# The second sharpening's low halves, made while turning

### Which function is being tuned?

```python
def _adj_from_feats(Xa, W1, W2, W3):
    logits = (Xa @ W1) @ W2 @ (Xa @ W3).T / TAU           # 2048 x 2048
    vals = sort(logits, descending)                       # by row
    k_i = sum(cumsum(softmax(vals)) < 0.9) + 1
    return softmax(logits where among the k_i largest of the row, else -inf)

for s in range(2):                                        # STEPS
    A = _adj_from_feats(Xa, W1, W2, W3)
    Xf = R @ Xf                                           # R: S + I, rows divided by their sums
    Xa = A @ Xa
    Z = Z + (Xf @ U1s[s] + Xa @ U2s[s])
```

### What was edited?

In the second sharpening y_lo is no longer made by VectorE. TensorE multiplies each four-byte 128 x 128 block of y by an identity scaled with 1024 (`id_up`, four bytes) and adds the product of the same block of y_hi with minus the identity (`id_less`, two bytes) in the same bank, which leaves the turned low half in four bytes. A bank of two kilobytes holds four such blocks and not eight, so the low turn takes four rounds in the two banks of before, and ScalarE evicts each round (128 x 512, four bytes to two). Low turns no longer wait for VectorE; y_lo and its twelve plus four passes are gone in this sharpening. The exponentials that overwrite y, and the next y_hi, now wait for the low turns. The first sharpening is left as it is.

```diff
@@ -1126,7 +1127,11 @@
             signs = work[:].bitcast(F8).rearrange("p (g n) -> p g n", g=G)
             unused = work[:].bitcast(F16)
             under = work[:, N // 2:N].rearrange("p (g n) -> p g n", g=G)
-        y_hi, y_lo = (m.sb(f"{n}{tag}", [P, N], F16) for n in ("y_hi", "y_lo"))
+        y_hi = m.sb(f"y_hi{tag}", [P, N], F16)
+        if direct:
+            y_lo = m.sb(f"y_lo{tag}", [P, N], F16)
+        else:
+            id_up, id_less = m.sb(f"id_up{tag}", [P, P]), m.sb(f"id_less{tag}", [P, P], F16)
         yT_hi, yT_lo = m.sb(f"yT_hi{tag}", [P, 2, NT, P], F16), m.sb(f"yT_lo{tag}", [P, NT, P], F16)
         id16 = m.sb(f"id16{tag}", [P, P], F16)
         o32 = m.sb(f"xo{tag}", [P, 1 if direct else 2, D])
@@ -1147,6 +1152,8 @@
         ok, pick = m.sb(f"ok{tag}", [P, G, 8]), m.sb(f"pick{tag}", [P, G, 8])
         lg_ps = m.ps(f"lg_ps{tag}", [P, N])
         tr_ps = [m.ps(f"ytr{tag}{i}", [P, 8, P], F16) for i in range(2)]
+        tr32_ps = [a[:].rearrange("p k n -> p (k n)").bitcast(F32).rearrange("p (k n) -> p k n", n=P) for a in tr_ps]
+        TURNS = 4 if direct else 6
         o_ps, f_ps = m.ps(f"xo_ps{tag}", [P, D]), m.ps(f"f_ps{tag}", [P, FW])
         names = ("lg_mm peak_done exp_done mid_ready act_own act_summed from_done sign_done y_done hi_done lo_done y_tr yT_ev prod "
                  "o_ready ohi olo s_own id_ready worst_ready worst_all")
@@ -1191,7 +1198,7 @@
 
         @block.tensor
         def _(pe):
-            pe.wait_ge(id_ready, 2)
+            pe.wait_ge(id_ready, 2 if direct else 6)
             pe.sem_inc(y_tr, 8)
             pe.sem_inc(prod, 2)
 
@@ -1217,10 +1224,20 @@
                     last.then_inc(f_mm, 1)
 
             def turn(t, s):
+                if s and not direct:
+                    y = rows[:, t // G % 2, t % G, :]
+                    for r in range(4):
+                        pe.wait_ge(yT_ev, TURNS * t + 2 + r + 1)
+                        for k in range(4):
+                            cols = bass.ts(4 * r + k, P)
+                            nc.tensor.matmul(tr32_ps[r % 2][:, k, :], y[:, cols], id_up[:], start=True, stop=False)
+                            last = nc.tensor.matmul(tr32_ps[r % 2][:, k, :], y_hi[:, cols], id_less[:], start=False, stop=True)
+                        last.then_inc(y_tr, 1)
+                    return
                 part = y_lo[:] if s else y_hi[:]
                 pe.wait_ge((hi_done, lo_done)[s], t + 2)
                 for r in range(2):
-                    pe.wait_ge(yT_ev, 4 * t + 2 * s + r + 1)
+                    pe.wait_ge(yT_ev, TURNS * t + 2 * s + r + 1)
                     for k in range(8):
                         last = nc.tensor.transpose(tr_ps[r][:, k, :], part[:, bass.ts(8 * r + k, P)], id16[:])
                     last.then_inc(y_tr, 1)
@@ -1228,7 +1245,7 @@
             def multiply(t):
                 b = t % 2
                 pe.wait_ge(o_ready, t + 4)
-                pe.wait_ge(yT_ev, 4 * t + 4 + 2)
+                pe.wait_ge(yT_ev, TURNS * (t + 1) + 2)
                 for k in range(NT):
                     for s, (a, x) in enumerate(((yT_hi[:, b], x_hi), (yT_hi[:, b], x_lo), (yT_lo, x_hi))):
                         last = nc.tensor.matmul(o_ps[:], a[:, k, :], x[:, k, :], start=(k == 0 and s == 0),
@@ -1266,7 +1283,10 @@
                 q, j = t // G, t % G
                 act.wait_ge(peak_done, t + 1)
                 if q >= 2:
-                    act.wait_ge(lo_done, t - 2 * G + 2)
+                    if direct:
+                        act.wait_ge(lo_done, t - 2 * G + 2)
+                    else:
+                        act.wait_ge(y_tr, TURNS * (t - 2 * G + 1) + 8)
                 if direct:
                     nc.scalar.activation(cand[:, q % 2, j, :], lc[:, j, :], ACT.Exp, bias=npeak[:, j:j + 1], scale=LOGIT_SCALE ** -2)
                 nc.scalar.activation(rows[:, q % 2, j, :], lg_ps[:], ACT.Exp, bias=npeak[:, j:j + 1], scale=LOGIT_SCALE ** -2,
@@ -1288,13 +1308,22 @@
 
             def high_part(t):
                 act.wait_ge(y_done, t + 1)
-                act.wait_ge(y_tr, 4 * t + 6)
-                act.wait_ge(lo_done, t + 1)
+                if direct:
+                    act.wait_ge(y_tr, 4 * t + 6)
+                    act.wait_ge(lo_done, t + 1)
+                else:
+                    act.wait_ge(y_tr, TURNS * t + 8)
                 nc.scalar.activation(y_hi[:], rows[:, t // G % 2, t % G, :], ACT.Copy, scale=SPLIT).then_inc(hi_done, 1)
 
             def turned(t, s):
+                if s and not direct:
+                    for r in range(4):
+                        act.wait_ge(y_tr, TURNS * t + 2 + r + 9)
+                        act.wait_ge(prod, t + 2)
+                        nc.scalar.activation(yT_lo[:, 4 * r:4 * r + 4, :], tr32_ps[r % 2], ACT.Copy).then_inc(yT_ev, 1)
+                    return
                 for r in range(2):
-                    act.wait_ge(y_tr, 4 * t + 2 * s + r + 9)
+                    act.wait_ge(y_tr, TURNS * t + 2 * s + r + 9)
                     act.wait_ge(prod, t + 1 + s)
                     nc.scalar.activation((yT_lo if s else yT_hi[:, t % 2])[:, 8 * r:8 * r + 8, :], tr_ps[r][:], ACT.Copy).then_inc(yT_ev, 1)
 
@@ -1438,6 +1467,13 @@
             pool.wait_ge(id_ready, 1)
             nc.gpsimd.affine_select(out=id16[:], in_=id16[:], compare_op=ALU.not_equal, fill=1.0, base=0,
                                     pattern=[[-1, P]], channel_multiplier=1).then_inc(id_ready, 1)
+            if not direct:
+                for n, (to, fill) in enumerate(((id_up, SPLIT), (id_less, -1.0))):
+                    nc.gpsimd.memset(to[:], 0.0).then_inc(id_ready, 1)
+                    pool.wait_ge(id_ready, 2 * n + 3)
+                    nc.gpsimd.affine_select(out=to[:], in_=to[:], compare_op=ALU.not_equal, fill=fill, base=0,
+                                            pattern=[[-1, P]], channel_multiplier=1).then_inc(id_ready, 1)
+
             def out_low(t):
                 if direct:
                     pool.wait_ge(ohi, t + 3)
@@ -1551,7 +1587,7 @@
                 C = cand[:, q % 2 if direct else 0]
 
                 def before(j):
-                    if q:
+                    if q and direct:
                         low_part(G * (q - 1) + j)
 
                 def following(j):
@@ -1681,7 +1717,7 @@
                 row_max(j)
             for q in range(NG):
                 group(q)
-            for j in range(G):
+            for j in range(G if direct else 0):
                 low_part(G * (NG - 1) + j)
             v.tensor_reduce(worst_row[:], worst[:], AX.X, ALU.max).then_inc(worst_ready, 1)
             dve.wait_ge(worst_all, 1)
```

### What did one profiled run look like?

One profiled execution on the slowest core, in us unless ns is written; L12 is line 12 of the kernel. 1 busy time (PEld: TensorE's weight loads), 2 busy tenths in 40 slices (PEclk: granted clock), 3 DMA queues, 4 the chain that ended last, 5 costly groups with the idle time before them and its releaser, 6 DMA issues. The chain is left out here.

```text
span 2994.4 us, 35039 instructions
## 1 busy us (share of the span) xinstructions
PE 1958.0 (65%) x12099; PEld 1188.5 (40%) x12112; DVE 1803.4 (60%) x3891; ACT 1089.9 (36%) x1276; POOL 492.1 (16%) x298
## 2 busy tenths in 40 slices
PE   3948777778372688988489964363727250197948
PEld 2627677668131334444244443242414120043423
DVE  4538888888455778873021169999999626300142
ACT  1426555656253234543132142544534211310030
POOL 0045666663100021110000000000000004100000
PEclk9979888889696899998799987686959575598958
DMA  5600000000302300000321122010000022301001
GB/s 189 224 29 22 21 21 21 21 21 11 113 25 104 133 25 22 18 22 18 103 85 65 45 46 43 4 22 4 20 3 21 4 106 92 115 1 56 1 0 57
DMA packets 94856, 146.31 MB, mean 49 GB/s; under 512 B 28936, under 2 KB 58504, under 8 KB 91016
## 3 DMA queue, kind: packets, MB, share of 16 engines
q1 hardware_dynamic: 83056, 130.65, 13.1%
q0 software_dynamic: 7232, 12.59, 2.0%
q10 hardware_dynamic: 4448, 1.57, 0.2%
HBM read 89.61 MB, written 55.18 MB: 48 GB/s over the span
## 5 line engine op out<-in xcount | busy, mean ns | idle before, releaser
L566 PE MATMUL acc<-VB,A 128*128 x2048 | 419.7, 269 | 149.6 <-DVE off L549 113.8
L566 PE MATMUL acc<-VB,off 128*128 x2048 | 416.6, 270 | 0.0
L505 ACT ACTIVATE A<-A,d_step 128x1024 bf16<-128x1024 f32 x256 | 277.6, 1160 | 198.8 <-DVE A L547 198.0
L1234 PE MATMUL xo_ps_s<-xs,yT_hi_s 128*128 128x512 f16 x1024 | 315.0, 390 | 7.4 <-ACT xo_s L1309 5.2
L566 PEld LDWEIGHTS acc<-VB,A 128*128 128x128 bf16 x2048 | 219.9, 107 | 183.4 <-issue 158.9
L549 DVE TENSOR_TENSOR off<-AT,A 128x2048 bf16<-128x2048 bf16 x128 | 273.6, 2138 | 4.4
L547 DVE TENSOR_TENSOR A<-A,AT 128x2048 bf16<-128x2048 bf16 x128 | 206.2, 1611 | 106.8 <-PE acc L566 63.3
L1225 PE MATMUL ytr_s<-id_s,y_hi_s 128*128 128x128 f16 x512 | 45.2, 259 | 320.1 <-ACT y_hi_s L1293 320.1
L566 PEld LDWEIGHTS acc<-VB,off 128*128 128x128 bf16 x2048 | 216.8, 106 | 7.1
L1062 PE MATMUL o_ps_l<-g_hi,M 128*128 128x512 f16 x256 | 98.0, 383 | 166.8 <-ACTq L1071 166.8
L1234 PE MATMUL xo_ps_s<-xs,yT_lo_s 128*128 128x512 f16 x512 | 198.6, 388 | 0.0
(11 more groups left out here) (400 smaller groups left out, 3868.2 us busy)
## 6 DMA issues: line engine op xcount, KB each, us to landing
adj_rows<-in_adj SPq DMA_DIRECT2D x16, 1024.0 KB, 5.5
adj<-adj_rows SPq DMA_DIRECT2D x16, 512.0 KB, 2.9
A<-s_rows SPq DMA_DIRECT2D x8, 1024.0 KB, 7.2
sym_rows<-adj SPq DMA_DIRECT2D x16, 512.0 KB, 4.3
enc<-num SPq DMA_DIRECT2D x16, 260.0 KB, 4.8
enc_in<-enc SPq DMA_DIRECT2D x16, 260.0 KB, 2.7
A<-in_x SPq DMA_DIRECT2D x1, 4096.0 KB, 16.4
xs<-in_x SPq DMA_DIRECT2D x1, 4096.0 KB, 16.4
```

Of the source, the lines that this page charges most:

```text
L505: nc.scalar.activation(step[:, k % 2, e, :], s_bc[:, b, half * HALF:(half + 1) * HALF], ACT.Sigmoid, bias=keep["d_step"][:, bass.ds(h * NT ...
L566: last = nc.tensor.matmul(acc[j][:, g, :], side[:, k, e, bass.ts(j, P)], VB[:, h % 2, 4 * i + 2 * k + e, g].rearrange("p k c -> p (k c)"), ...
L1234: last = nc.tensor.matmul(o_ps[:], a[:, k, :], x[:, k, :], start=(k == 0 and s == 0), stop=(k == NT - 1 and s == 2))
```

### What were the times without the change?

| | |
|---|---|
| median of 3 runs | 2990.66 us (2981.99 to 2996.29) |
| the profiled execution's own time | 2996.14 us |
| its span | 2994.4 us |
| mean granted TensorE clock | 0.829 |
| TensorE busy | 1958.0 us (65%) |
| VectorE busy | 1803.4 us (60%) |
| ScalarE busy | 1089.9 us (36%) |
| second sharpening, first full pass of its search to its last low half | 1761.1 to 2415.7 us |
| VectorE busy from 1900 to 2040 us | 135.45 of 140 us |
| TensorE busy from 1900 to 2040 us | 81.14 of 140 us, clock 0.79 |

### Did it help?

Run time went up by 1.2%.

The change made the kernel slower: 3022.71 us median of 4 runs (3016.84 to 3029.94) against 2987.73 us (2981.99 to 2996.29) before, ratio 1.0116, 95% interval 1.0077 to 1.0155, so +35 us (interval +23 to +46).

A forecast was written before the change was run, and what follows sets the result against it. VectorE was taken to set the pace in the first three groups, but TensorE's dearer low turn to delay it: +30 us in two groups, +2 in the next, +27 in the tail, sum +59, 3048 us, range 3010 to 3090.

The forecast's parts named there:

- the low turn's wait for ScalarE's evictions: Second sharpening's searches: four rounds in two banks make the last rounds wait for evictions that ScalarE does after its sums.
- The price of the product: TensorE's low turn: 0.21 us per 128-column record, 0.49 a block with the two-byte product, 7.8 us per tile, 6.8 more.
- The tail: Last four tiles, where VectorE only waits: low turn in series with the multiply, 4 x 6.8 = +27 us.
- The searches: Three groups with output work: about +15 us in each of two with next logits, +2 in the one without.
- the logits stand behind the low turn: TensorE's order in two groups: late logits delay VectorE's row maxima, some 7, 14 and 20 us at the three maxima.
- the removed passes forgive none: VectorE in the searches: the twelve removed passes, 27.5 us, make up for none of the row maxima's lateness.
- The other side: Whole kernel: TensorE's slack hides four-byte products, VectorE gives back 27.5 us, tail costs 8, about 2971 us; faster by over 0.5%: 0.09.

### Why was the prediction right, and where its terms were not?

The forecast was slower, 3048 us in a range of 3010 to 3090; 3022.71 us was measured, +35 where the sum said about +59. The direction held, and so did its main reason, that dearer work on TensorE reaches VectorE through the chain; the terms had the wrong sizes, and one step, the low turn's wait for ScalarE's evictions, is hardly there in the trace. (The stated 3048 is also 2 us short of its own sum, 2990.66 + 59 = 3049.7.)

**The main cause.** The change takes a low-half pass of 2.3 us a tile from VectorE and gives TensorE four-byte products, in a chain that both ScalarE and VectorE wait for. That price is the main cause. The stage of the second sharpening, 680.9 us before and 713.7 after, can be walked through in steps, which add up by construction: removing the passes alone, -22.7 us (a kernel with nothing but that ran at 0.9919 of before); turning in four rounds of four blocks with four evictions at the old price, +23.5 us; the four-byte product, +32.0 us (with one two-byte product in its place the changed kernel ran at 0.9992 of before). Together +32.8. In another order the shares of the smaller two change, and that of the price stays between 31 and 40 us: the kernel before with only its low turns lengthened, by some 62 us in sum where the change lengthened them by some 80, was already 31.2 us slower in this stage (the whole kernel ran at 1.0100 of before, the changed one at 1.0116), and without passes and in two rounds about the same lengthening cost 39.7. The four rounds cost 23.5 us at the old price but at most 15.8 at the new one, most of which is, by estimate, a difference in price; the passes were worth 22.7 us at the old price in two rounds, 14.2 at about the new price in two rounds, and 9.2 at the new price in four. So the price on TensorE is the largest cause in every order, and which of the other two is larger isn't settled.

**The price of the product was overestimated.** The prediction put a 128-column record of a four-byte product at 0.21 us, on a line between 0.1 us (16 columns) and 0.59 us (512 columns), and a block at 0.49 us. The trace shows 0.28 us for the pair of records and 0.055 for the two-byte product: 0.33 us a block, 5.3 us a tile and not 7.8 at full clock (in the first tile of a group, which begins at a granted clock of 0.50, the low turn took 6.2 to 10.2). The 512-column record costs 1.16 ns a column, and the 128-column record 1.09 ns a column: between these two sizes the cost is about proportional, so the 0.1 us of 16 columns reads as a floor under it and not as an offset to be added. The Trainium skill (FP8 and Floating Point Precision, TensorE Precision Notes) has a true four-byte product take four passes through the array; the trace shows two records, together about five times the 0.055 us of a two-byte product of the same columns, more than four passes of that length would take. The Trainium skill (TensorE: Matmul & The Clock Gate, Weight-path perf modes) also says that the fast weight load is not used for four-byte weights; here the weight-load rows of the four-byte blocks have a median of 192 ns, those of two-byte blocks 98 ns.

**The tail: +27 forecast, +7.5 measured.** The prediction set four low turns at +6.8 us each in series. A turn is only +4.4 us (5.3 against 0.9). About 1.0 of that is hidden, because after the change one eviction of 0.60 us follows the end of the turn where before 1.5 us of a pair of 1.94 us did, so tiles take about 3.4 us more (22.5 against 19.1). And the first tile gains: its low half no longer stands behind VectorE's masks (the four passes that leave y in the rows), so its eviction starts 8.8 us and not 12.5 us after the first mask. The sum is three turns of 3.4, one us at the end, less 3.7: 7.5 us.

**The searches: +32 forecast, +25.2 measured.** By group +15, +15 and +2 were forecast and +12.8, +5.7 and +6.6 measured. One part of the chain was right: the logits stand behind the low turn, and VectorE's row maxima behind those (18.0 us of waits where there were none). They came 2.2, 8.0 and 9.4 us late in the search of group 1 and 0.5, 5.7 and 7.1 in that of group 2, where 7, 14 and 20 were forecast. The step that failed is the reason given ahead of it, that the low turn's last rounds wait for evictions behind ScalarE's sums: TensorE waited for them once in the three searches, for 0.6 us. With one two-byte product in place of the pair it waited 20.8 us, in all twelve tiles; the price of the product covers that wait. What the prediction missed is the other end of the chain. TensorE's units and next high turn come late as well, ScalarE evicts them ahead of its sums, and VectorE waits for the sums: 37.0 us, twice as much, 18.8 of them in the last search, which has no logits. With the logits moved ahead of the low turn the first kind of wait vanished and the second grew to 47.9 us; the stage was 7 us shorter in one profile, which the whole times don't confirm. That +32 came so near to +25.2 is partly luck: a block priced half too high, against waits for sums that the forecast left out.

**That the removed passes forgive none failed.** The prediction let VectorE's missing passes make up for nothing of the lateness. With the passes put back into the changed kernel, the stage was 9.2 us longer. So about a third of the 27.5 us was still kept; at the old price and in two rounds 22.7 us were.

**The other side, 2971 us,** in which TensorE hides the new products and VectorE gives back its passes, needed slack on TensorE. From 1900 to 2040 us TensorE was busy 58% of the time before the change, but not evenly. It was idle in the candidates part of a search, and once a search's output work was under way it had next to none left, as the windows view of the kernel before shows (stretch, length, then busy us of PE, PEld, DVE, ACT, POOL, granted clock, DMA share, GB/s):

```profile
2088.00:2096.00 8.00, 8.00 (x47) 3.88 (x45) 7.23 (x13) 7.97 (x9) 0.84 (x1) 1.00 0.14 17
2096.00:2104.00 8.00, 8.00 (x62) 5.25 (x61) 7.76 (x12) 7.97 (x10) 0.00 (x0) 1.00 0.06 23
2104.00:2112.00 8.00, 8.00 (x56) 4.63 (x55) 7.97 (x7) 6.70 (x7) 0.85 (x1) 1.00 0.20 29
2112.00:2120.00 8.00, 8.00 (x55) 4.54 (x54) 7.76 (x13) 6.15 (x7) 0.00 (x0) 1.00 0.00 0
```

TensorE shows no idle time in these 32 us, VectorE at most a tenth, and ScalarE is nearly full in the first half. Work added to TensorE there lengthens the stretch: lengthening the low turns alone, with nothing taken from VectorE, cost the stage 31.2 us.

### What carries over to other kernels?

Before work moves to an engine that is less busy, follow that engine's own order through the stretch and ask who waits for each thing behind the new work; a busy share of 58% hid a stretch without slack. Count the handshakes as well as the work: turning into four-byte banks doubled the rounds, and at the old price the third round of every tile waited for an eviction in another engine's fixed order; there the rounds cost 23.5 us, as much as 16 passes of VectorE were worth. Such costs don't add: with the dear product that wait was all but covered. Price an instruction of a new size by the rows' floor and slope apart, not by a line through a floor value and a large one.

### What did the runs show of the hardware?

A four-byte 128 x 128 product with 128 columns takes 0.28 us in a stream at full clock and leaves two records, a two-byte one 0.055 us; at a granted clock of 0.50 (from 1904.8 to 1909.8 us after the change, the first tile of a group, TensorE idle before its turns), the 1.2 GHz level, the whole block took 0.64 us and not 0.33. A ScalarE eviction of 512 four-byte elements out of a bank took 0.60 us, 1024 two-byte ones 1.02 us, so four evictions of the first kind cost 2.4 us against 2.0 for two of the second. Turns alone raised the clock: in the kernel without passes whose low turns were repeated, TensorE had been idle for 60.7 us, from 1913.9 us on it did nothing but turns, and the granted clock was 0.50 from 1914 to 1919 us and 1.00 from 1920 to 1922, while it was still turning. And the untouched attention stage was 15 us shorter in one profile than in the other with the granted clock at 0.91 and not 0.85: of two profiles of a kernel of this length, only the stretch that the change touches can be compared to a few us.
